# Inverse key lengths written block-diagonal by GpSimd and spread by one matmul; the attention mask added in four column tiles

## The chip, the cores and the metric

The kernel is one program on the 8 cores of a Trainium2 chip, written engine by engine with semaphores. Each core has a matmul engine (PE, with its weight loads PEld), a vector engine (DVE), a scalar engine (ACT), GpSimd (POOL) and the queue that starts DMAs (SP). No data pass between cores. The metric is the device time of the slowest core, in microseconds (us).

## The reference, cut to what matters

A transformer stack is run twice with the same weights, before and after one attention over whole sequences. The stack has 6 layers of local attention and a feed-forward part, 16 heads of 64 features, windows of 32 tokens. The part that the change touches is, for each head:

```
q = q / max(|q|, 1e-12) * q_scale      # lengths per token and head
k = k / max(|k|, 1e-12) * k_scale
q, k = rotary(q), rotary(k)
sim = 8 * q . k                        # 32 queries by 64 keys, own window and the one before
sim = where(mask, -huge, sim)          # the band, and no keys before the first window
attn = softmax(sim);  out = attn @ v
```

Four sequences of 512 tokens lie on eight cores, two cores to a sequence. The first stack is computed whole by both; of the second each computes what its own 352 tokens need.

## The kernel before, in words

Features or channels lie on partitions, tokens on the free axis. The program runs 24 **steps**: a step is a layer and a chunk of tokens. In the first stack (steps 0 to 11) each layer has two chunks of 256 tokens, that is two tiles of 128. In the second (steps 12 to 23) the first chunk has 256 or 224 tokens (two tiles) and the second 128 (one tile). Each step is four **groups** g = 0 to 3 of four heads, so there are 96 **units** (u = 4 * step + g). What is called the first chunk of a layer is an even step, the second an odd one.

For one unit the work goes round the engines like this (lines are those of the kernel before):

- PE projects keys and queries (L453, L454, L456), 12 matmuls, and sums their squares to rows (L401) in 32-column tiles of the array: the partition of a row tells window q = 0 to 3 of its tile and head half.
- DVE clamps the squared lengths (L1093). ACT guesses the inverse root by Ln and Exp (L808, L810). DVE corrects the guess by a Newton step of three instructions (L941, L944, L947); the last writes `inv_rows`. For the keys `inv_rows` holds [128 partitions = 4 windows x 32, tiles x 32 tokens].
- PE spreads the inverse key lengths to the features, `spread_keys` (L391): one matmul for each window q, with the 128x128 float32 weights `row_sel[:, q, :]`, which pick the rows of that window. They write columns of `p_ksp` in PSUM. The trace counts a float32 matmul as two PE instructions, so the four are x8.
- DVE multiplies the rotated keys by it (L1052, `k_normed`); ACT and DVE place the result in `khat` (L791, L1065).
- GpSimd adds the rotary terms (L1312 for keys, L1318 for queries, `k_rotated` and `q_rotated`), scales scores (L1299), normalises probabilities (L1305) and splits weights (L1356).
- PE makes the scores one unit later, `scores`: first a bf16 matmul of the 128x128 identity with the mask over 512 columns (256 for one tile) starts the PSUM bank (L497), then 16 matmuls of 256 columns in 32-column tiles (8 for one tile) are added (L503). DVE takes row maxima (L1116) and subtracts them (L1030).
- Heads (L481, L486), output projection (L571), mean (L577), layer norm and feed-forward (L601, L612) of earlier units stand between.

The order of work is written out by hand: each engine has for each g a list of calls, and a semaphore wait in front of each. An engine does its list strictly in order. In PE's list `spread_keys(u)` stands last in g = 0 and 1, before `heads(u - 2)` in g = 2, and between `gates_and_values()` (L601) and `down()` (L612) in g = 3. The next thing behind it in g = 0 and 1 is the projection of the next unit. On DVE, behind `inv_rows` come the maxima (g = 0 and 3) or the query terms (L1039, g = 1 and 2).

Of the kernel before, what the change touches and what calls it, by code (L numbers as in the profile page):

```python
# [27 lines left out]
P = 128  # L28
# [117 lines left out]
def macaron(nc, x_t, w_qk, w_v, w_o, w_1, w_2, vec, rot, rot2, mask, ident, a_w, sel, spread_sel, roles, out):  # L146
    with ExitStack() as ctx:
# [3 lines left out]
        def sem(name):  # L151
# [20 lines left out]
        head_sel = sb("head_sel", [P, WIN])  # L172
        mean_w = sb("mean_w", [P, P])
        row_sel = sb("row_sel", [P, WPT, P])


        xs = sb("xs", [P, 2, CT], F32R)
# [12 lines left out]
        guess = sb("guess", [P, 2, CTL * WIN])  # L190
        newton = sb("newton", [P, 2, 2, CTL * WIN])
        inv_rows = sb("inv_rows", [P, 2, CTL * WIN])
        inv_q = sb("inv_q", [P, 2, CTL, WIN])
        ln_log = sb("ln_log", [P, TILES * WIN])
        ln_guess = sb("ln_guess", [P, TILES * WIN])
# [55 lines left out]
        summed, clamped, logged, guessed, rooted, q_turned = (  # L251
            sem(s) for s in ("summed", "clamped", "logged", "guessed", "rooted", "q_turned"))
        newtoned, ln_newtoned = sem("newtoned"), sem("ln_newtoned")
        spread_k, k_norm, keys_set, keys_set_too = sem("spread_k"), sem("k_norm"), sem("keys_set"), sem("keys_set_too")
        scored, maxed, shifted, scaled, expd = sem("scored"), sem("maxed"), sem("shifted"), sem("scaled"), sem("expd")
        rows_summed, sums_inverted, normed = sem("rows_summed"), sem("sums_inverted"), sem("normed")
# [16 lines left out]
        out_stored = sem("out_stored")  # L273

        block = ctx.enter_context(nc.Block())
        STATES, CONSTS, CASTS, CONSTS_SET, CLEARED = 2 * 16, 7 * 16, 2, 4, 3

        def has(g, back, prev, cur):

# [101 lines left out]
        def _(pe):  # L381
# [61 lines left out]
            def body(n, prev, cur):  # L443
                for g in range(GROUPS):
# [46 lines left out]
                    def scores(v):  # L491

                        m, gv = divmod(v, GROUPS)
                        qr = q_rotated[:, v % 2, :, :]
                        width = GH * 2 * WIN
                        bank = pS[v % 2]
                        mm(bank[:, 0:TL[m] * width], identity16[:], mask16[:, MASK_OF[m], 0:TL[m] * width],  # L497
                           start=True, stop=False, skip_group_check=True)
                        for j in range(TL[m]):
                            for ab in range(2):  # L500
                                for q in range(min(WPT, WINS[m] - WPT * j)):
                                    w = WPT * j + q
                                    last = mm(bank[WIN * q:WIN * (q + 1), j * width:(j + 1) * width],  # L503
                                              qr[:, ab, WIN * w:WIN * (w + 1)],
                                              khat[:, gv, ab, :, WIN * w:WIN * (w + 2)],
                                              start=False, stop=(ab == 1), skip_group_check=True)
                        last.then_inc(scored, 1)
# [42 lines left out]

                    def spread_keys(v):

                        pe.wait_ge(rooted, v + 1)
                        need(pe, k_norm, v)
                        spread(inv_rows[:, 1, :], p_ksp, lambda q: with_window(v // GROUPS, q)).then_inc(spread_k, 1)

                    def masked_scores(v):

# [371 lines left out]
        def _(dve):  # L930
# [4 lines left out]
            v.memset(eps[:], LN_EPS * ROOT_UP ** 2).then_inc(consts_set, 1)  # L935
            dve.wait_ge(state_in, STATES)
            dve.wait_ge(consts_set, CONSTS_SET)

            def newton_root(root, first, square, work, done, count, bound, at_least):

# [59 lines left out]
            def body(n, prev, cur):  # L1000
                for g in range(GROUPS):
# [94 lines left out]
                    def root_lengths():  # L1096
                        used = TL[n] * WIN
                        dve.wait_ge(guessed, u + 1)
                        need(dve, spread_k, u)
                        need(dve, q_turned, u)  # L1100
                        newton_root(inv_rows[:, :, 0:used], guess[:, :, 0:used], norm2[:, :, 0:used],
                                    (newton[:, 0, :, 0:used], newton[:, 1, :, 0:used]), newtoned, u + 1, ALU.max, NORM_EPS ** 2)\
                            .then_inc(rooted, 1)
# [178 lines left out]
        def _(pool):  # L1282
            tt = nc.gpsimd.tensor_tensor

            def body(n, prev, cur):
                for g in range(GROUPS):
# [27 lines left out]
                    def rotate_queries():  # L1314
# [3 lines left out]
                        tt(q_rotated[:, u % 2, :, 0:t], q_terms[:, 0::2, 0:t], q_terms[:, 1::2, 0:t], ALU.add)\  # L1318
                            .then_inc(q_rot, 1)

                    if g == 0:
                        if prev:
                            scale_scores(u - 2)
                            normalise_probs(u - 2)
                        if cur:
                            rotate_keys()
                            split_weights()
                            rotate_queries()
                    elif g == 1:
                        if prev:  # L1330
                            scale_scores(u - 2)
                            normalise_probs(u - 2)
                        if cur:
                            rotate_keys()
                            split_weights()
                            rotate_queries()
                    elif g == 2:
                        if cur:
                            scale_scores(u - 2)
                            normalise_probs(u - 2)  # L1340
                            rotate_keys()
                            split_weights()
                            rotate_queries()
                    else:
                        if cur:
# [2 lines left out]
                            rotate_keys()  # L1348
                            split_weights()
                            rotate_queries()  # L1350

            def split_low(k, part):

# [1 line left out]
                high, low = (split_part(part)[:, i, :] for i in range(2))  # L1355
                tt(low, raw_part(part), high.bitcast(F32), ALU.subtract).then_inc(w_low, 1)  # L1356

            for buf in (khat, band, band_past):
                nc.gpsimd.memset(buf[:], 0.0).then_inc(cleared, 1)
            pool.wait_ge(cleared, CLEARED)  # L1360
            for part in SPLIT_ORDER:
                split_low(0, part)
            emit(body, 0)
# [88 lines left out]
```

## Time and profile before

| | |
|---|---|
| median of 2 runs | 1348.56 us (1344.52 and 1352.59) |
| the profiled execution | 1342.91 us |
| span of its slowest core (core 1) | 1341.1 us |
| busy PE, PEld | 1133.4 us (85%), 828.0 us (62%) |
| busy DVE, ACT, POOL | 967.0 (72%), 845.8 (63%), 497.3 us (37%) |
| mean granted clock of PE, core 1 | 0.873 of 2.4 GHz |

Busy time says which engine does much; it does not say what the end waits for. For that the chain of waits is read: it goes back from the last instruction, at each step to what released it. The timeline shows an instruction group's start, its length, and in brackets how long its engine stood idle before it and which instruction ended that ("issue" is none that the profile shows). Ends of PE instructions are modelled.

### The profile page before, as it was taken

How to read it: one execution, taken by the hardware profiler on the slowest of the kernel's cores; microseconds unless marked ns; L12 is line 12 of the kernel's file. 1: busy time of each engine (PE TensorE's matmuls, PEld its weight loads, DVE VectorE, ACT ScalarE, POOL GpSimd, SP SyncE). 2: the span in 40 equal slices, each digit the busy share in tenths (PEclk: the TensorE clock that was granted, in tenths of full speed). 3: DMA queues.
4: the chain of work that ended last, by engine and by line, in shares of the span. 5: the costliest groups of instructions: out<-in, count | busy, mean ns of one | idle time of the engine just before them, and what ended most of it. 6: DMA issues, size and time to landing. Idle time of an engine off the chain costs nothing.

```text
span 1341.1 us, 29618 instructions; the slowest of 8 cores (1329.1 to 1341.1 us)
## 1 busy us (share of the span) xinstructions
PE 1133.4 (85%) x11042; PEld 828.0 (62%) x11042; DVE 967.0 (72%) x2122; ACT 845.8 (63%) x1912; POOL 497.3 (37%) x463
## 2 busy tenths in 40 slices
PE   3789988988988988888867789988988889899896
PEld 2556666666666665665544566666666666676674
DVE  3897787887797888789513685786766876957862
ACT  2667586685775775877622475586666766757663
POOL 5453343444434444435200342443332443433320
PEclk9898898998998998999878787888877997968876
DMA  7200210210110120021100110210210210300000
GB/s 227 53 12 1 56 41 1 56 41 1 53 45 2 32 56 11 2 63 34 64 0 1 52 45 1 56 41 1 56 41 2 57 41 14 80 6 5 13 2 6
DMA packets 65469, 46.04 MB, mean 34 GB/s; under 512 B 52016, under 2 KB 53808, under 8 KB 65072
## 3 DMA queue, kind: packets, MB, share of 16 engines
q1 hardware_dynamic: 65328, 44.15, 12.4%
q8 instruction: 90, 1.47, 0.4%
q14 instruction: 51, 0.42, 0.1%
HBM read 37.67 MB, written 0.18 MB: 28 GB/s over the span
## 4 chain that ended last, share of the span: by engine, by line
PE 48%; DVE 23%; ACT 17%; issue 10%; DMA 1%; DVEq 1%; SPq 0%; ACTq 0%
PE psum L486 11%; PE psum L391 5%; DVE q_terms L1039 5%; PE psum L571 4%; PE psum L481 4%; PE psum L503 4%; PE psum L453 4%; PE psum L456 3%; PE psum L601 3%; ACT band L777 3%; ACT band L769 3%; PE psum L454 3%; DVE newton L944 3%; PE psum L401 2%; DVE k_terms L1039 2%
## 5 line engine op out<-in xcount | busy, mean ns | idle before, releaser
L486 PE MATMUL psum<-band,V 128*64 128x128 f32 (+2 forms) x1344 | 201.0, 331 | 25.0 <-ACT band L777 19.1
L1305 POOL TENSOR_TENSOR probs<-probs,inv_sum 128x512 f32<-128x512 f32 (+1 forms) x96 | 89.8, 935 | 305.2 <-DVE inv_sum L1009 305.2
L503 PE MATMUL psum<-khat,q_rotated 128*32 128x256 f32 x2608 | 175.9, 402 | 0.0
L1312 POOL TENSOR_TENSOR k_rotated<-k_terms 128x512 f32<-128x512 f32 (+2 forms) x96 | 107.0, 1114 | 181.5 <-DVE k_terms L1039 181.0
L791 ACT ACTIVATE khat<-k_normed 32x512 f32<-32x512 f32 (+2 forms) x192 | 108.0, 562 | 90.7 <-DVE k_normed L1052 88.4
L1318 POOL TENSOR_TENSOR q_rotated<-q_terms 128x512 f32<-128x512 f32 (+2 forms) x96 | 107.4, 1119 | 148.6 <-DVE q_terms L1039 148.6
L391 PE MATMUL psum<-inv_rows,row_sel 128*128 128x64 f32 (+1 forms) x768 | 106.8, 284 | 62.5 <-DVE inv_rows L947 62.4
L486 PEld LDWEIGHTS psum<-band,V 128*64 128x64 f32 x1344 | 129.1, 155 | 45.2 <-ACT band L777 23.3
L391 PEld LDWEIGHTS psum<-inv_rows,row_sel 128*128 128x128 f32 x768 | 97.4, 197 | 96.3 <-DVE inv_rows L947 91.5
L1299 POOL TENSOR_TENSOR probs<-probs,inv_q 128x512 f32<-128x512 f32 (+1 forms) x96 | 94.5, 984 | 136.7 <-DVE probs L1030 136.7
L1039 DVE SCALAR_TENSOR_TENSOR k_terms<-psum,vecs,rotary 128x512 f32<-128x512 f32 (+2 forms) x192 | 118.3, 657 | 35.6 <-ACT squares L797 35.6
L453 PE MATMUL psum<-xs,wqk_split 128*128 128x256 f32 (+2 forms) x384 | 131.0, 341 | 13.5 <-ACT xs L735 11.5
L797 ACT ACTIVATE squares<-psum 128x512 f32<-128x512 f32 (+2 forms) x192 | 97.4, 527 | 47.6 <-PE psum L456 45.9
L456 PE MATMUL psum<-xs,wqk_split 128*128 128x256 f32 (+2 forms) x384 | 124.1, 323 | 2.7 <-DVE xs L968 2.0
L454 PE MATMUL psum<-xs,wqk_split 128*128 128x256 f32 (+2 forms) x384 | 122.9, 320 | 0.0
L503 PEld LDWEIGHTS psum<-khat,q_rotated 128*32 128x32 f32 x2608 | 79.6, 114 | 68.0 <-issue 27.2
L1039 DVE SCALAR_TENSOR_TENSOR q_terms<-psum,vecs,rotary 128x512 f32<-128x512 f32 (+2 forms) x192 | 118.3, 657 | 0.4 <-issue 0.2
L769 ACT ACTIVATE band<-probs_t 32x256 f32<-32x256 f32 (+1 forms) x288 | 109.5, 380 | 6.9 <-DVE probs_t L1018 1.5
L777 ACT ACTIVATE band<-probs_t 32x256 f32<-32x256 f32 (+1 forms) x288 | 109.6, 380 | 3.4
L453 PEld LDWEIGHTS psum<-xs,wqk_split 128*128 128x128 f32 x384 | 88.2, 230 | 21.1 <-issue 20.0
L1065 DVE COPY khat<-k_normed 32x512 f32<-32x512 f32 (+2 forms) x192 | 94.2, 491 | 2.2
L456 PEld LDWEIGHTS psum<-xs,wqk_split 128*128 128x128 f32 x384 | 89.5, 233 | 4.9 <-DVE xs L968 4.5
(128 smaller groups left out, 2269.7 us busy)
## 6 DMA issues: line engine op xcount, KB each, us to landing
wqk<-w_qk_dram SPq DMA_DIRECT2D x48, 256.0 KB, 5.4
wv<-w_v_dram SPq DMA_DIRECT2D x12, 512.0 KB, 6.3
wo<-w_o_dram SPq DMA_DIRECT2D x12, 512.0 KB, 4.3
khat<-khat SPq DMA_DIRECT2D x48, 128.0 KB, 2.4
rotary<-rot_dram SPq DMA_DIRECT2D x2, 2048.0 KB, 10.7
w<-w_dram SPq DMA_DIRECT2D x12, 341.0 KB, 4.6
w<-w_dram SPq DMA_DIRECT2D x12, 192.0 KB, 3.0
V<-mask_dram SPq DMA_DIRECT2D x1, 768.0 KB, 6.1
```

Of the source, the lines that this page charges most:

```text
L391: last = mm(by_window[:, 0:tiles_of(q), q, :], row_sel[:, q, :], rows[:, 0:tiles_of(q) * WIN], start=True, stop=True)
L453: mm(out, high, xs[:, 0, 0:TOK[n]], start=True, stop=False)
L454: mm(out, low, xs[:, 0, 0:TOK[n]], start=False, stop=False)
L456: last = mm(out, high, xs[:, 1, 0:TOK[n]], start=False, stop=True)
L486: last = mm(p_heads[rows_out, pair, P * j:P * j + wide], V[:, m % 3, j, feat:feat + DH], band[:, j, h, 0:wide], start=(j == 0 and not has_ ...
L503: last = mm(bank[WIN * q:WIN * (q + 1), j * width:(j + 1) * width], qr[:, ab, WIN * w:WIN * (w + 1)], khat[:, gv, ab, :, WIN * w:WIN * (w ...
L769: run(band[rows, 0:nj, :, WIN * q:WIN * (q + 1)], probs_t[rows, 0:nj, :, 1, :], ACT.Copy)
L777: last = run(band[WIN * (q - 1):WIN * q, 0:nj, :, WIN * q:WIN * (q + 1)], probs_t[rows, 0:nj, :, 0, :], ACT.Copy)
L791: last = run(khat[rows, gw, :, h, WIN:WIN + TOK[m]], k_normed[rows, :, 0:TOK[m]], ACT.Copy)
L1039: last = v.scalar_tensor_tensor(out=dst[:, half::2, 0:TOK[n]], in0=src[:, half, 0:TOK[n]].unsqueeze(1).to_broadcast([P, 2, TOK[n]]), scala ...
L1312: tt(k_rotated[:, :, 0:t], k_terms[:, 0::2, 0:t], k_terms[:, 1::2, 0:t], ALU.add).then_inc(k_rot, 1)
L1318: tt(q_rotated[:, u % 2, :, 0:t], q_terms[:, 0::2, 0:t], q_terms[:, 1::2, 0:t], ALU.add)\
```

## The change

One new POOL instruction per unit writes `inv_by_window`: [128, 4 windows, tiles x 32], a copy of the key part of `inv_rows` for each window with zeros in the rows of the other windows. It is a product with `own_window`, a 0/1 table set at the start. One matmul then spreads it with the 128x128 weights `any_row_sel`, the sum of the four `row_sel`. It has 256 columns for two tiles and 128 for one. PE waits for POOL (`windowed`) where it waited for DVE (`rooted`). The identity matmul of the mask becomes four matmuls with 32 columns of the identity each, one for each 32-column tile of the array.

```diff
+        any_row_sel = sb("any_row_sel", [P, P])
+        own_window = sb("own_window", [P, WPT])
+        inv_by_window = sb("inv_by_window", [P, WPT, CTL * WIN])
...
                     def scores(v):
...
-                        mm(bank[:, 0:TL[m] * width], identity16[:], mask16[:, MASK_OF[m], 0:TL[m] * width],
-                           start=True, stop=False, skip_group_check=True)
+                        for q in range(WPT):
+                            mm(bank[WIN * q:WIN * (q + 1), 0:TL[m] * width], identity16[:, WIN * q:WIN * (q + 1)],
+                               mask16[:, MASK_OF[m], 0:TL[m] * width], start=True, stop=False, skip_group_check=True)
...
                     def spread_keys(v):
 
-                        pe.wait_ge(rooted, v + 1)
+                        pe.wait_ge(windowed, v + 1)
                         need(pe, k_norm, v)
-                        spread(inv_rows[:, 1, :], p_ksp, lambda q: with_window(v // GROUPS, q)).then_inc(spread_k, 1)
+                        tl = TL[v // GROUPS]
+                        mm(p_ksp.rearrange("p (j q t) -> p q j t", q=WPT, t=WIN)[:, :, 0:tl, :], any_row_sel[:],
+                           inv_by_window[:, :, 0:tl * WIN].rearrange("p q (j t) -> p q j t", t=WIN),
+                           start=True, stop=True).then_inc(spread_k, 1)
...
# DVE, once, before the first layer norm:
+            v.reduce_sum(any_row_sel[:], row_sel[:].rearrange("p q m -> p m q"), AX_X).then_inc(consts_cast, 1)
...
                     def root_lengths():
                         used = TL[n] * WIN
                         dve.wait_ge(guessed, u + 1)
-                        need(dve, spread_k, u)
+                        need(dve, windowed, u)
...
# GpSimd:
+                    def window_rows():
+                        used = TL[n] * WIN
+                        pool.wait_ge(rooted, u + 1)
+                        need(pool, spread_k, u)
+                        tt(inv_by_window[:, :, 0:used], inv_rows[:, 1, 0:used].unsqueeze(1).to_broadcast([P, WPT, used]),
+                           own_window[:].unsqueeze(2).to_broadcast([P, WPT, used]), ALU.mult).then_inc(windowed, 1)
...
-            for buf in (khat, band, band_past):
+            for buf in (khat, band, band_past, own_window):
                 nc.gpsimd.memset(buf[:], 0.0).then_inc(cleared, 1)
             pool.wait_ge(cleared, CLEARED)
+            for q in range(WPT):
+                nc.gpsimd.memset(own_window[WIN * q:WIN * (q + 1), q:q + 1], 1.0).then_inc(own_set, 1)
+            pool.wait_ge(own_set, WPT)
```

On PE, in g = 2 of step 0: the sums of squares, the mask, the scores of the unit before, the spread, the first of the heads. Before:

```order
L401 MATMUL psum<-squares,head_sel 32x64 x16
L497 MATMUL psum<-mask,identity 128x512
L503 MATMUL psum<-khat,q_rotated 32x256 x16
L391 MATMUL psum<-inv_rows,row_sel 128x2x32 x4
L486 MATMUL psum<-band,V 64x160
```

And in the changed kernel:

```order
L405 MATMUL psum<-squares,head_sel 32x64 x16
L502 MATMUL psum<-mask,identity 32x512 x4
L508 MATMUL psum<-khat,q_rotated 32x256 x16
L561 MATMUL psum<-inv_by_window,any_row_sel 128x4x2x32
L490 MATMUL psum<-band,V 64x160
```

The places are the same; the mask is now in tiles of 32 partitions like its neighbours, and the spread is one matmul.

On POOL, the changed kernel, units g = 2 (from its key terms on) and g = 3 of step 1, with the first instruction of step 2 at the end (L1308 scales scores, L1314 normalises, L1321 and L1327 add key and query terms, L1376 splits weights, L1334 is the new one):

```order
L1321 TENSOR_TENSOR k_rotated<-k_terms 128x512
L1376 TENSOR_TENSOR wv_split<-wv,wv_split 128x512
L1334 TENSOR_TENSOR inv_by_window<-inv_rows,own_window 128x256
L1327 TENSOR_TENSOR q_rotated<-q_terms 128x512
L1308 TENSOR_TENSOR probs<-probs,inv_q 128x512
L1314 TENSOR_TENSOR probs<-probs,inv_sum 128x512
L1321 TENSOR_TENSOR k_rotated<-k_terms 128x512
L1376 TENSOR_TENSOR wv_split<-wv,wv_split 128x512
L1327 TENSOR_TENSOR q_rotated<-q_terms 128x512
L1334 TENSOR_TENSOR inv_by_window<-inv_rows,own_window 128x256
L1308 TENSOR_TENSOR probs<-probs,inv_q 128x512
```

The new instruction stands ahead of the query terms in g = 1 and 2 and behind them in g = 0 and 3, which is the order in which DVE makes `q_terms` and `inv_rows` in those groups. The other POOL instructions keep their order.

## Rows read from the trace of the kernel before

**Rows 1.** The page, part 4: shares of the chain that ended last.

```profile
PE 48%; DVE 23%; ACT 17%; issue 10%; DMA 1%; DVEq 1%; SPq 0%; ACTq 0%
```

**Rows 2.** The chain in order of time, layer from 454 us; start us, us, what.

```profile
454.82 1.10 PE psum L391 x8
...
463.57 0.23 PE psum L497
...
465.67 1.03 PE psum L391 x8
```

**Rows 3.** Timeline, second chunk, g = 0; start, us, instruction [idle before <-releaser].

```profile
608.96 1.32 POOL L1318 TENSOR_TENSOR q_rotated<-q_terms 128x512 f32<-128x512 f32 x1
609.19 1.24 DVE L944 SCALAR_TENSOR_TENSOR newton<-norm,newton 128x128 f32<-128x128 f32 x1
...
610.46 0.29 DVE L947 SCALAR_TENSOR_TENSOR inv_rows<-newton,guess 128x128 f32<-128x128 f32 x1
...
610.67 0.68 DVE L1116 TENSOR_REDUCE row_max<-psum 128x8 f32<-128x512 f32 x1
...
610.81 1.10 PE L391 MATMUL psum<-inv_rows,row_sel 128*128 128x64 f32 x8 [1.55 <-DVE inv_rows L947]
...
611.72 0.36 PE L453 MATMUL psum<-xs,wqk_split 128*128 128x256 f32 x1
...
612.00 0.68 DVE L1052 TENSOR_TENSOR k_normed<-k_rotated,psum 128x512 f32<-128x512 f32 x1
...
612.16 1.04 POOL L1299 TENSOR_TENSOR probs<-probs,inv_q 128x512 f32<-128x512 f32 x1 [1.89 <-DVE probs L1030]
```

**Rows 4.** POOL groups by shape: operation, tile, shapes xcount | busy us, mean ns.

```profile
L1305 POOL TENSOR_TENSOR probs<-probs,inv_sum 128x512 f32<-128x512 f32 x72 | 75.1, 1043 | 220.3 <-DVE inv_sum L1009 220.3
...
L1312 POOL TENSOR_TENSOR k_rotated<-k_terms 128x256 f32<-128x256 f32 x24 | 17.5, 729 | 24.1 <-DVE k_terms L1039 24.1
...
L1305 POOL TENSOR_TENSOR probs<-probs,inv_sum 128x256 f32<-128x256 f32 x24 | 14.7, 612 | 84.9 <-DVE inv_sum L1009 84.9
```

**Rows 5.** Timeline, first chunk, g = 2: mask, scores, mean, spread.

```profile
581.86 0.39 PE L497 MATMUL psum<-mask,identity 128*128 128x512 bf16 x1
...
582.17 1.45 PEld L503 LDWEIGHTS psum<-khat,q_rotated 128*32 128x32 f32 x32 [0.23 <-issue]
...
583.76 0.29 DVE L944 SCALAR_TENSOR_TENSOR newton<-norm,newton 128x128 f32<-128x128 f32 x1
584.04 0.70 PE L577 MATMUL psum<-z_shift,mean_w 128*128 128x256 f32 x2
...
584.58 1.00 PE L391 MATMUL psum<-inv_rows,row_sel 128*128 128x64 f32 x8
```

**Rows 6.** Timeline, first chunk, g = 1: PE late for the inverse lengths.

```profile
570.91 0.29 DVE L947 SCALAR_TENSOR_TENSOR inv_rows<-newton,guess 128x128 f32<-128x128 f32 x1
...
571.62 1.10 PE L391 MATMUL psum<-inv_rows,row_sel 128*128 128x64 f32 x8
```

**Rows 7.** PE timeline, g = 2 (second chunk) and g = 3 (first).

```profile
598.79 1.54 PE L612 MATMUL psum<-hidden,w 128*128 128x256 f32 x6 [0.20 <-DVE hidden L1156]
...
633.58 1.60 PE L391 MATMUL psum<-inv_rows,row_sel 128*128 128x64 f32 x8 [1.28 <-DVE inv_rows L947]
635.76 0.41 PE L481 MATMUL psum<-band_past,V 32*64 32x32 f32 x2 [0.58 <-ACT band L777]
```

**Rows 8.** Timeline, second stack, one tile, g = 1.

```profile
900.34 1.08 PE L391 MATMUL psum<-inv_rows,row_sel 128*128 128x32 f32 x8 [1.51 <-DVE inv_rows L947]
```

**Rows 9.** Busy by stretch: us, PE, PEld, DVE, ACT, POOL, granted clock, DMA.

```profile
635.00:640.00 5.00, 4.42 (x19) 3.09 (x18) 3.57 (x8) 1.11 (x3) 2.24 (x2) 0.50 0.00 0
640.00:645.00 5.00, 5.00 (x33) 4.10 (x31) 1.47 (x5) 1.89 (x5) 0.44 (x1) 0.57 0.00 0
```

**Rows 10.** All cores: span and mean granted clock of two.

```profile
core 1: 1341.1 us, clock 0.873
core 3: 1329.1 us, clock 0.883
```

More of the change, by code:

```diff
@@ L253, in macaron @@
         newtoned, ln_newtoned = sem("newtoned"), sem("ln_newtoned")
+        windowed, own_set = sem("windowed"), sem("own_set")
         spread_k, k_norm, keys_set, keys_set_too = sem("spread_k"), sem("k_norm"), sem("keys_set"), sem("keys_set_too")
@@ L275, in macaron @@
         block = ctx.enter_context(nc.Block())
-        STATES, CONSTS, CASTS, CONSTS_SET, CLEARED = 2 * 16, 7 * 16, 2, 4, 3
+        STATES, CONSTS, CASTS, CONSTS_SET, CLEARED = 2 * 16, 7 * 16, 3, 4, 4
         def has(g, back, prev, cur):
@@ L1328, in body @@
                             rotate_queries()
+                            window_rows()
                     elif g == 1:
@@ L1335, in body @@
                             split_weights()
+                            window_rows()
                             rotate_queries()
@@ L1342, in body @@
                             split_weights()
+                            window_rows()
                             rotate_queries()
@@ L1350, in body @@
                             rotate_queries()
+                            window_rows()
             def split_low(k, part):
```

## The prediction

> **What bounds the kernel now.** I read four views in this order. The page's chain of waits first: no engine bounds the kernel. PE has 48% of the chain, DVE 23%, ACT 17% [rows 1], so an instruction is worth what it moves on that chain, not what it is busy. Then the chain in order of time, to see where it touches the two places that change. It goes through a spread of inverse key lengths 32 times (of 96 units) and through a mask matmul 24 times; one of each kind stands in [rows 2]. Then the timeline around those places, which tells whether PE stood waiting for `inv_rows` or came late, and what stands behind. Last the granted clock by stretch and by core.
>
> What the timeline shows of the 96 units: in g = 0 PE always waits, as at 610.81, 1.55 us idle and started 0.06 us after `inv_rows` ended at 610.75 [rows 3]. In g = 1 of the two-tile first chunks it mostly comes late: `inv_rows` ends at 571.20, the spread starts at 571.62 [rows 6]. In g = 2 what follows the spread waits for ACT's `band` anyway: the spread starts at 633.58, the heads at 635.76 [rows 7]. In g = 3 what follows, `down`, waits for DVE's `hidden` [rows 7]. In the one-tile chunks of the second stack PE waits in g = 0 and 1 [rows 8].
>
> **The spread.** Removed are four float32 matmuls, eight PE instructions: 1.10 us from start to end, and the next instruction starts 0.91 us after the first (610.81 to 611.72) [rows 3]. Added is one float32 matmul of 256 columns. The trace has one of the same shape and weights' size, the mean of L577: 0.70 us to its end, and the next starts after 0.54 us (584.04 to 584.58) [rows 5]. So with two tiles PE goes on 0.37 us earlier after the start and the result is there 0.40 us earlier. With one tile there are still eight instructions of 32 columns before, at 0.91 / 8 = 0.114 us each, and two now: six fewer, 0.68 us.
>
> Added on the way is the POOL product. Its nearest row is the product with an operand broadcast, L1305 with 256 elements: 0.61 us; the sum of two full operands, L1312, takes 0.73 us, and 512 elements 1.04 us [rows 4]. From 1.04 at 512 and 0.61 at 256 elements, 128 elements come to about 0.40 us, an estimate. The hand-over from DVE to POOL is 0.08 us (`k_normed` and the shifted scores: DVE's L1030 ends at 612.08, L1299 starts at 612.16) [rows 3]; from POOL to PE no row has it, I take the 0.06 us of DVE to PE, bounds 0 and 0.1. So PE starts 0.08 + 0.61 + 0.06 = 0.75 us after `inv_rows` instead of 0.06: 0.69 us later with two tiles, 0.48 us with one. The POOL queue adds nothing: in every unit POOL is idle when `inv_rows` ends, and its next instruction comes after the new one would be done, because it needs `q_terms` or the shifted scores that DVE makes later. In [rows 3] `q_rotated` ends at 610.28 and L1299 starts at 612.16.
>
> The sum by place, as change of the chain:
> - g = 0, two tiles, first chunks (12 units, all on the chain): PE restarts 0.69 - 0.37 = 0.32 us later. 12 x 0.32 = +3.8.
> - g = 0, second chunks of the first stack (6): the chain goes over DVE's maxima to `k_normed` at 612.00, with the spread's end at 611.91 and some 0.04 us to hand over, so it is tied. 0.69 - 0.40 - 0.05 = 0.24 us each: +1.4.
> - g = 1, first chunks (6 on the chain): the start moves from 0.42 to 0.75 us after `inv_rows`, then 0.37 is saved: -0.04 each; one of them is so late that it gains the whole 0.37, and so does one g = 2 unit at the second stack's start. Together -1.0.
> - One tile, g = 0 and 1 (12): 0.48 - 0.68 = -0.20 each: -2.4.
> - g = 2 and g = 3 elsewhere: nothing. The added 0.69 us lie under the wait for `band` (635.76, while PE would be free again at 633.58 + 0.69 + 0.54 = 634.81) and for `hidden`. `k_normed` stands there behind other DVE work that ends later; were it gone, each would cost the 0.3 us of g = 0.
>
> **The mask.** The scores' first weights are loaded 0.31 us after the mask starts, with 0.23 us of that idle [rows 5]. 512 columns at 2.4 GHz are 0.21 us. As tiles like the scores' own the four masks stream beside each other for 0.21 us, and the weights behind them can be loaded meanwhile. I take 0.13 us each as gained, about the 0.10 us between 0.31 and 0.21 and a little for the change before the mask; bounds: 0.31 us if it vanishes, and a loss of 3 x 0.21 = 0.64 us if the four run one after another. 24 are on the chain; in 5 of them (g = 1) the spread behind now waits for POOL, so 19 x 0.13 = -2.5.
>
> The Trainium skill, TensorEngine Tiling (Array Packing), Tiling Modes, Key Properties, says that a change of tiling mode drains the engine, and tiles of one mode run in parallel. The 0.23 us of idle PEld agrees. By that rule a mask between sums of squares and scores would lose both drains, 2 x 0.23 us; 19 x 0.46 = 9 us in place of 2.5, which is a rival below.
>
> **The rest.** `any_row_sel` is one reduction of 512 elements on DVE at the start, 0.68 us by the maxima's row [rows 3], ahead of the first layer norm, mostly under the loads: +0.3, bounds 0 and 0.7. The four small memsets and the changed semaphore in `root_lengths` cost nothing: `windowed` of the unit before is long there.
>
> Sum: 3.8 + 1.4 - 1.0 - 2.4 - 2.5 + 0.3 = -0.4 us. The profiled execution took 1342.91 us, its span is 1341.1; the median of the two runs is 1348.56, but the three executions are 1342.91, 1344.52 and 1352.59, with 1344.52 in the middle. On that scale I forecast **1344 us**.
>
> **The rivals.**
> - Drains count (a gain). If both changes of mode around a mask cost 0.23 us, and the g = 0 restart is not what binds, the sum is -9 - 1.0 - 2.4 + 0.3, -12 us: 1332. For it: the idle PEld. Against: in g = 0 and 1 the mask stands behind V's 128x128 matmuls, so that a change remains.
> - PE's work counts as such (a larger gain). PE loses 72 x 0.37 + 24 x 0.68 = 43 us of issue and 96 x 0.13 = 12 us of masks; half of it on the end gives 1316, all of it 1289. Against: PE has under half of the chain, and waits for `inv_rows` in most g = 0 and 1 units.
> - POOL costs more, by its price or by DVE. A product as long as 512 elements' would add 0.43 us at 18 units of g = 0, +8 us. Or DVE is held: L944 takes 0.29 us when POOL is idle [rows 5] but 1.24 us when L1318 runs, and ends 0.15 us behind it [rows 3]. If the instruction behind `inv_rows` (the maxima, or the query terms) were held like that for 0.5 us in 36 units of g = 0 and 1 with two tiles, +18 us. Together 1352 to 1362. Against: the maxima read PSUM, and L1116 and L1039 elsewhere keep their length beside POOL. The Trainium skill, SBUF — State Buffer, Who interferes with whom, has DVE and GpSimd block each other fully where DVE has two SBUF inputs or a 2-port mode; the trace agrees for L944. By that rule the maxima and the query terms are free, and this rival falls away.
> - The four masks run one after another: 24 x 0.64 = +15, 1359. Then the change does not do what it says. Against: the scores' 32 instructions of 32 columns run side by side.
> - **The clock falls more often (the other side).** PE idles longer before the spread in g = 0, 1.55 + 0.69 us plus the shorter spread behind, and does less. After such a gap, in g = 2 of a second chunk, the clock is 0.50 from 635 on and 0.57 to 645 [rows 9], so 1.2 GHz for nearly 10 us. That loss, (0.50 x 5 + 0.43 x 5) / 1341 = 0.0035 of mean clock, is worth 4.2 us by the two cores whose clocks differ by 0.010 and spans by 12.0 us [rows 10]. It decides from seven more such falls on (29 us). In the 12 g = 0 places of the first stack: +50, 1394; in six of them +25, 1369. For it: these are the places where the wait grows. Against: 1.5 us of idle there leaves the clock whole in every layer of the first stack.
>
> **How the numbers follow.** Chances: forecast 0.46, drains 0.14, PE's work 0.08, POOL dearer or DVE held 0.16, masks serial 0.04, clock with up to six falls 0.07, with more 0.05. The range 1328 to 1364 takes in the first two and the fourth and fifth with the bounds of the unknown prices (masks to -7, hand-over to +0.04 x 18), and leaves out PE's work and the clock, 0.20. Within 2% of the time before, 1322 to 1375, about what a measurement of this kernel can tell from no change, lie all but PE's work and the many falls. Faster by over 2%: 0.08, slower by over 2%: 0.06, within: 0.86.
>
> **What would show it.** The new POOL group at 0.61 us a piece with two tiles and no POOL instruction late behind it; PE starting some 0.75 us after `inv_rows` in g = 0; one spread of x2 with the next start 0.54 us later; the maxima still 0.68 us; the scores' weights starting about 0.2 us after the mask, without 0.23 us of idle; the chain in g = 0 through the POOL product, which it does not touch today; mean clock within 0.01 of 0.873. Wrong would make it: PE idle in g = 0 growing into falls of the clock, masks of x4 taking 0.8 us, a gain in units where PE waited.

## The result: 0.9% slower, and the profile after

The changed kernel takes 1357.21 us (median of 28 runs), the kernel before 1343.31 us in the runs shared with it (27). The ratio is 1.009, 95% interval 1.007 to 1.0109: slower, by 12 us by the ratio and 14 by the medians. (Medians are of all executions; ratios and intervals leave out those in which the cores of one die ran slower.) 1344 was forecast, as no change. The measured time lies in the range of 1328 to 1364, but the direction is missed: the sum said -0.4 us.

The page of the changed kernel, profiled execution 1356.16 us: its chain, and the granted clock of PE in 40 slices.

```profile
span 1354.4 us, 29239 instructions; the slowest of 8 cores (1338.3 to 1354.4 us)
...
PEclk9898998898998998889868797777988867988876
...
PE 43%; ACT 17%; DVE 17%; issue 13%; POOL 8%; DMA 1%; SPq 0%; DVEq 0%; POOLq 0%; ACTq 0%
```

The chain now goes through POOL for 8%, which [rows 1] did not have at all. That alone could be read as the loss. The timeline of a g = 0 place says otherwise (fourth layer of the first stack, second chunk; lines are the changed kernel's: L956 is the old L947, L561 the new spread, L457 the projection, L1061 `k_normed`).

```profile
404.30 0.29 DVE L956 SCALAR_TENSOR_TENSOR inv_rows<-newton,guess 128x128 f32<-128x128 f32 x1
404.51 0.68 DVE L1125 TENSOR_REDUCE row_max<-psum 128x8 f32<-128x512 f32 x1
...
404.68 0.61 POOL L1334 TENSOR_TENSOR inv_by_window<-inv_rows,own_window 128x256 f32<-128x256 f32 x1 [0.56 <-DVE inv_rows L956]
...
405.34 1.22 PE L561 MATMUL psum<-inv_by_window,any_row_sel 128*128 128x256 f32 x2 [2.19 <-POOL inv_by_window L1334]
406.00 0.78 PE L457 MATMUL psum<-xs,wqk_split 128*128 128x256 f32 x1
...
406.60 0.69 DVE L1061 TENSOR_TENSOR k_normed<-k_rotated,psum 128x512 f32<-128x512 f32 x1 [0.68 <-PE psum L561]
```

PE starts 0.75 us after `inv_rows` (404.59 to 405.34), as forecast, POOL takes 0.61 us and starts at once, the maxima keep their 0.68 us. But PE has stood idle for 2.19 us instead of 1.55 [rows 3], and this spread takes 1.22 us where the reading of L577 gave 0.70: from 405.0 to 408.4 us the granted clock was at its lower level, 1.2 GHz. The stretches around it, with the granted clock in the third last column:

```profile
396.00:401.00 5.00, 5.00 (x73) 4.02 (x72) 3.21 (x7) 3.93 (x8) 1.73 (x2) 0.79 0.68 198
401.00:406.00 5.00, 2.81 (x30) 1.68 (x22) 4.82 (x8) 4.08 (x11) 3.73 (x4) 0.90 0.29 66
406.00:411.00 5.00, 5.00 (x43) 4.20 (x45) 3.57 (x9) 3.39 (x7) 1.77 (x2) 0.76 0.02 3
```

The clock fell from 2.4 to 1.2 GHz within the gap (the 0.79 of the first line is an earlier fall), and fell again at the same place of the next layer, where PE resumes at 513.7 us. Core 1 of the kernel before resumes there at 504.8 us and had 1.00 around it:

```profile
510.00:515.00 5.00, 2.51 (x17) 1.69 (x10) 4.66 (x8) 3.22 (x8) 3.73 (x4) 0.92 0.32 67
515.00:520.00 5.00, 5.00 (x61) 4.02 (x60) 3.85 (x9) 4.00 (x8) 1.61 (x3) 0.74 0.02 5
```

```profile
500.00:505.00 5.00, 3.47 (x49) 1.75 (x39) 4.93 (x9) 4.83 (x12) 3.81 (x3) 1.00 0.34 64
505.00:510.00 5.00, 4.87 (x64) 4.04 (x67) 4.61 (x10) 3.38 (x8) 1.41 (x2) 1.00 0.06 19
```

(The first fence is the changed kernel's core 3, the second core 1 of the kernel before. The kernel before has such falls too, at fewer places; the count stands further down.) Four of the eight cores of the changed kernel, span and mean clock:

```profile
core 0: 1353.0 us, clock 0.860
core 1: 1341.3 us, clock 0.866
core 2: 1339.6 us, clock 0.871
core 3: 1354.4 us, clock 0.859
```

The core at 0.871 takes 1339.6 us; before, a core at 0.873 took 1341.1 [rows 10]. In the other executions on record cores of the changed kernel at 0.875 took 1333 to 1337 us; the one at 0.875 of the kernel before took 1336.0. At equal clock the two kernels take the same time within 3 us. The mean clock over the eight cores of the profiled executions fell from 0.877 to 0.866, and the mean span rose from 1335 to 1345 us.

The mask did what was forecast, and more. Its four matmuls run beside each other, the scores start 0.22 us after (400.07 to 400.29, before 0.32), and their weights follow the mask's with no idle time, where [rows 5] had 0.23 us. The mask also starts beside the last matmul of the sums of squares (L405), for which it waited before. (PE, then PEld.)

```profile
400.07 0.38 PE L502 MATMUL psum<-mask,identity 128*32 128x512 bf16 x1
...
400.08 0.22 PE L405 MATMUL psum<-squares,head_sel 128*32 128x64 f32 x1
...
400.10 0.41 PE L502 MATMUL psum<-mask,identity 128*32 128x512 bf16 x3
400.29 1.95 PE L508 MATMUL psum<-khat,q_rotated 128*32 128x256 f32 x32
```

```profile
400.02 0.10 PEld L502 LDWEIGHTS psum<-mask,identity 128*32 128x32 bf16 x1
...
400.11 1.65 PEld L508 LDWEIGHTS psum<-khat,q_rotated 128*32 128x32 f32 x31
```

### The profile page after: what moved, and what is told of

The parts are those of the page before. It is cut to its first block, busy times and chain, and to the rows that moved or that the text cites. A ratio compares the mean times of both kernels' runs of the same rounds, so it can differ in the third digit from the quotient of the medians.

```text
span 1354.4 us, 29239 instructions; the slowest of 8 cores (1338.3 to 1354.4 us)
## 1 busy us (share of the span) xinstructions
PE 1094.3 (81%) x10754; PEld 794.0 (59%) x10754; DVE 964.0 (71%) x2123; ACT 845.5 (62%) x1912; POOL 551.3 (41%) x564
## 4 chain that ended last, share of the span: by engine, by line
PE 43%; ACT 17%; DVE 17%; issue 13%; POOL 8%; DMA 1%; SPq 0%; DVEq 0%; POOLq 0%; ACTq 0%
PE psum L490 11%; PE psum L579 4%; PE psum L485 4%; PE psum L508 4%; PE psum L457 3%; ACT band L785 3%; ACT band L777 3%; PE psum L609 3%; DVE k_terms L1048 3%; PE psum L460 3%; PE psum L458 3%; DVE q_terms L1048 2%; ACT khat L799 2%; POOL wqk_split L1376 2%; PE psum L395 2%
## 5 line engine op out<-in xcount | busy, mean ns | idle before, releaser
L490 PE MATMUL psum<-band,V 128*64 128x128 f32 (+2 forms) x1344 | 211.2, 349 | 24.0 <-ACT band L785 17.4
L1314 POOL TENSOR_TENSOR probs<-probs,inv_sum 128x512 f32<-128x512 f32 (+1 forms) x96 | 89.8, 935 | 309.4 <-DVE inv_sum L1018 309.4
L1321 POOL TENSOR_TENSOR k_rotated<-k_terms 128x512 f32<-128x512 f32 (+2 forms) x96 | 106.9, 1114 | 185.3 <-DVE k_terms L1048 184.7
L490 PEld LDWEIGHTS psum<-band,V 128*64 128x64 f32 x1344 | 137.3, 165 | 48.7 <-ACT band L785 25.1
L561 PE MATMUL psum<-inv_by_window,any_row_sel 128*128 128x256 f32 (+1 forms) x192 | 65.7, 426 | 117.3 <-POOL inv_by_window L1334 117.2
L457 PE MATMUL psum<-xs,wqk_split 128*128 128x256 f32 (+2 forms) x384 | 140.2, 365 | 14.0 <-ACT xs L743 12.0
L460 PE MATMUL psum<-xs,wqk_split 128*128 128x256 f32 (+2 forms) x384 | 127.4, 332 | 2.6 <-DVE xs L977 2.2
L1308 POOL TENSOR_TENSOR probs<-probs,inv_q 128x512 f32<-128x512 f32 (+1 forms) x96 | 94.5, 984 | 83.1 <-DVE probs L1039 83.1
L458 PE MATMUL psum<-xs,wqk_split 128*128 128x256 f32 (+2 forms) x384 | 126.9, 331 | 0.0
L508 PEld LDWEIGHTS psum<-khat,q_rotated 128*32 128x32 f32 x2608 | 99.9, 115 | 44.5 <-issue 7.7
L1327 POOL TENSOR_TENSOR q_rotated<-q_terms 128x512 f32<-128x512 f32 (+2 forms) x96 | 107.5, 1120 | 37.0 <-DVE q_terms L1048 37.0
L561 PEld LDWEIGHTS psum<-inv_by_window,any_row_sel 128*128 128x128 f32 x192 | 30.6, 198 | 155.3 <-POOL inv_by_window L1334 154.2
L457 PEld LDWEIGHTS psum<-xs,wqk_split 128*128 128x128 f32 x384 | 92.6, 241 | 23.5 <-issue 21.6
L1334 POOL TENSOR_TENSOR inv_by_window<-inv_rows,own_window 128x256 f32<-128x256 f32 (+1 forms) x96 | 53.6, 559 | 111.0 <-DVE inv_rows L956 110.1
L460 PEld LDWEIGHTS psum<-xs,wqk_split 128*128 128x128 f32 x384 | 93.5, 244 | 4.0 <-DVE xs L977 4.0
```

Source lines behind the costliest of these rows:

```text
L457: mm(out, high, xs[:, 0, 0:TOK[n]], start=True, stop=False)
L458: mm(out, low, xs[:, 0, 0:TOK[n]], start=False, stop=False)
L460: last = mm(out, high, xs[:, 1, 0:TOK[n]], start=False, stop=True)
L490: last = mm(p_heads[rows_out, pair, P * j:P * j + wide], V[:, m % 3, j, feat:feat + DH], band[:, j, h, 0:wide], start=(j == 0 and not has_ ...
L1321: tt(k_rotated[:, :, 0:t], k_terms[:, 0::2, 0:t], k_terms[:, 1::2, 0:t], ALU.add).then_inc(k_rot, 1)
```

## The experiments

Three theories. CLOCK: the chain at equal clock is unchanged, and the loss is PE's granted clock, which falls in more stretches. WAIT: the wait for POOL costs by itself. MASK: the mask tiles cost by themselves. Ratios, with their 95% intervals, are against the kernel before on the same chip: its median is 1343.3 us for the change, and 1345.6 to 1345.9 us for e1 to e12. "Clock" and "half" are of the profiled execution, mean over its eight cores: the granted clock, and the us for which it stood at 1.2 GHz, counted from the clock records of the kept traces. The one profiled execution of the kernel before has 0.877 and 332 us.

| run | median us | ratio | clock | half |
|---|---|---|---|---|
| the change | 1357.2 | 1.009 (1.007 to 1.0109) | 0.866 | 363 |
| e1, spread alone | 1371.7 | 1.0207 (1.016 to 1.0253) | 0.839 | 408 |
| e2, mask alone | 1359.1 | 1.0092 (1.0064 to 1.0119) | 0.853 | 373 |
| e5, wait without saving | 1394.2 | 1.0369 (1.0339 to 1.0398) | 0.855 | 404 |
| e6, saving without wait | 1338.6 | 0.9921 (0.9891 to 0.9951) | 0.876 | 317 |
| e3, the change, g = 0 gaps filled | 1343.6 | 0.9989 (0.9966 to 1.0011) | 0.879 | 324 |
| e4, before, g = 0 gaps filled | 1332.7 | 0.9906 (0.9869 to 0.9944) | 0.889 | 296 |
| e7, mask alone, g = 0 gaps filled | 1340.6 | 0.9963 (0.9943 to 0.9984) | 0.883 | 313 |
| e8, before, g = 0 and 2 filled | 1317.9 | 0.9792 (0.9768 to 0.9817) | 0.916 | 223 |
| e9, before, nearly all gaps filled | 1276.3 | 0.9482 (0.9452 to 0.9513) | 0.948 | 118 |
| e10, the change, the same | 1275.5 | 0.9482 (0.9455 to 0.951) | 0.955 | 117 |
| e11, spread alone, the same | 1277.5 | 0.9493 (0.9462 to 0.9525) | 0.948 | 119 |
| e12, mask alone, the same | 1273.9 | 0.9458 (0.9434 to 0.9482) | 0.958 | 107 |

The kernel before with nearly all gaps filled, e9, has 214 us less at half clock and is 69 us faster, so one us at half clock costs some 0.32 us (an estimate from these two). From this alone the change would lose 10 us (measured 12 to 14), e1 24 (26), e2 13 (13), e3 would gain 3 (2), e7 6 (5), e4 12 (13) and e8 35 (28). In e5 and e6 the chain changes too.

### The parts of the change alone

**e1**, the change with the mask as before:

```diff
-                        for q in range(WPT):
-                            mm(bank[WIN * q:WIN * (q + 1), 0:TL[m] * width], identity16[:, WIN * q:WIN * (q + 1)],
-                               mask16[:, MASK_OF[m], 0:TL[m] * width], start=True, stop=False, skip_group_check=True)
+                        mm(bank[:, 0:TL[m] * width], identity16[:], mask16[:, MASK_OF[m], 0:TL[m] * width],
+                           start=True, stop=False, skip_group_check=True)
```

> The POOL product and the single spread matmul of the change, with the mask as one 512-column matmul as before. Theory CLOCK (the chain at equal clock is unchanged, and the change costs time because PE's granted clock falls in more stretches: mean over the cores 0.866 against 0.8765): the loss sits with the spread, since that is where PE's work is taken away and its gap grows; some +9 to +14 us over the kernel before, mean clock near 0.867. Rival MASK (the four mask tiles are what costs): within 3 us of the kernel before, and the clock back at 0.876. Rival WAIT (the wait for POOL costs directly in g = 0): +10 us or more at an unchanged clock of 0.876.

Measured: 26 us slower, 1371.7, more than CLOCK's 9 to 14 and more than the whole change. WAIT's "+10 us or more" came in time, but not its unchanged clock. The profiled cores stand between 1350.8 us at 0.862 and 1380.5 us at 0.824, and 0.839 is the lowest of this kernel's executions (0.839 to 0.867). At equal clock no loss of this size is there: in other executions two cores at 0.875 took 1337.8 and 1338.8 us, those of the kernel before at 0.875 on this chip 1335.8 to 1338.5.

**e2**, the kernel before with the mask in four tiles (the same lines the other way round):

> The kernel before with the mask alone in four 32-column tiles. By the sum of the prediction -2.5 us. CLOCK: -3 to +2 us, clock within 0.002 of the kernel before. MASK: +10 us or more.

Measured: 13 us slower. So MASK's number came, and CLOCK's was missed; but the clock fell as well, to 0.853. Why a shorter mask can lengthen a gap, the trace shows. Second chunk, g = 0, the kernel before and then e2: from the sums of squares to the next matmul behind the scores it is 2.81 us before and 2.57 now. What is saved PE stands idle, since `inv_rows` comes no earlier: 1.78 us instead of 1.55 [rows 3].

```profile
605.49 0.69 PE L401 MATMUL psum<-squares,head_sel 128*32 128x64 f32 x32
...
608.30 0.50 PE L467 MATMUL psum<-wv_split,xs 128*128 128x512 f32 x1
```

```profile
622.29 0.68 PE L401 MATMUL psum<-squares,head_sel 128*32 128x64 f32 x31
...
624.86 0.50 PE L467 MATMUL psum<-wv_split,xs 128*128 128x512 f32 x1
...
627.60 1.10 PE L391 MATMUL psum<-inv_rows,row_sel 128*128 128x64 f32 x8 [1.78 <-DVE inv_rows L948]
```

The two parts lose 26 and 13 us alone and 14 together. Fixed costs of instructions on a chain would add up; the time at half clock did not add up either (76, 41 and 31 us more).

**e5**, POOL in front, four matmuls kept (mask as before), against the change:

```diff
                         pe.wait_ge(windowed, v + 1)
...
-                        tl = TL[v // GROUPS]
-                        mm(p_ksp.rearrange("p (j q t) -> p q j t", q=WPT, t=WIN)[:, :, 0:tl, :], any_row_sel[:],
-                           inv_by_window[:, :, 0:tl * WIN].rearrange("p q (j t) -> p q j t", t=WIN),
-                           start=True, stop=True).then_inc(spread_k, 1)
+                        spread(inv_rows[:, 1, :], p_ksp, lambda q: with_window(v // GROUPS, q)).then_inc(spread_k, 1)
...
                         need(dve, windowed, u)
+                        need(dve, spread_k, u)
```

> The POOL product stands in front and PE waits for it, but the four old spread matmuls are kept and read inv_rows: the wait without the saving. WAIT: 18 places of g = 0 with two tiles x 0.69 and 12 of one tile x 0.48, up to +18 us, at an unchanged clock. CLOCK: the same +12 to +18 of chain and on top a lower clock if the length of the gap is what lowers it (to 0.867, +9 more, some 1370); if it is the amount of PE work that counts, the clock stays at 0.875.

Measured: 48 us slower at a clock of 0.855. A wait without a saving does cost on the chain, so WAIT has a part here, but its 18 us are not enough. The 72 us more at half clock are worth some 23 by the estimate above; 7 us are left over. PE does all its old work here, so a drop in its work is not needed for the clock to fall more often: the longer gaps did it.

**e6**, one matmul of a constant tile, no POOL product, mask as before, against the kernel before. The keys are then scaled by a constant instead of their lengths, so the output is not the reference's; only the time counts:

```diff
                         pe.wait_ge(rooted, v + 1)
                         need(pe, k_norm, v)
-                        spread(inv_rows[:, 1, :], p_ksp, lambda q: with_window(v // GROUPS, q)).then_inc(spread_k, 1)
+                        tl = TL[v // GROUPS]
+                        mm(p_ksp.rearrange("p (j q t) -> p q j t", q=WPT, t=WIN)[:, :, 0:tl, :], any_row_sel[:],
+                           inv_by_window[:, :, 0:tl * WIN].rearrange("p q (j t) -> p q j t", t=WIN),
+                           start=True, stop=True).then_inc(spread_k, 1)
...
-            for buf in (khat, band, band_past):
-                nc.gpsimd.memset(buf[:], 0.0).then_inc(cleared, 1)
+            for buf in (khat, band, band_past, inv_by_window):
+                nc.gpsimd.memset(buf[:], 0.001 if buf is inv_by_window else 0.0).then_inc(cleared, 1)
```

> One spread matmul of the new shape that reads a constant tile; no POOL product, PE waits for inv_rows as before. So the keys are scaled by a constant and not by their lengths. The saving without the wait. By the chain alone -0.5 us at 18 places of g = 0 with two tiles and -0.6 at 18 with one tile, about -15 us, 1328. CLOCK: the mean clock falls below 0.876 because PE does 43 us less, and gives back part, so 1328 to 1343. WAIT: the full -15 at an unchanged clock.

Measured: 1338.6 us, 7 us faster in the median, 11 us by the ratio. The time is in CLOCK's range, but the reason it gave is missed: the clock did not fall, it stays at 0.876. The unchanged clock is WAIT's, but its 1328 us is missed by 10, so at an unchanged clock the shorter spread gave less on the chain than the 15 us that both theories took. PE does as little as in e1 but waits no longer than before. From e6 to e1, one POOL product in front of the spread, the time rises by 33 us; 0.69 us at 18 places and 0.48 at 12 are 18.

### The gaps filled

The direct test gives PE something to do in its gaps. The result is written to the score bank that is free and overwritten by the next mask; nobody reads it. (The cut is in the form that e8 has; e3, e4 and e7 have the same matmuls written out in `spread_keys`.)

```diff
+            def fill(v, times):
+                need(pe, shifted, v - 1)
+                for _ in range(times):
+                    mm(pS[v % 2][:, 0:P], mean_w[:], identity[:], start=True, stop=True)
...
                     def spread_keys(v):
+                        if v % GROUPS == 0 and TL[v // GROUPS] > 1:
+                            fill(v, 5)          # 8 in the changed kernel
```

**e3**, so filled, the change:

> The changed kernel, and in PE's gap before the spread of g = 0 (chunks of two tiles, 18 places) eight more float32 matmuls of 128 columns into a PSUM bank that is free, whose results nobody reads. They take some 1.8 us, and PE is idle for some 2.2 us there, so on the chain they are nothing. CLOCK: the falls behind g = 0 (8.7 a core in the first stack, against 4.6 before the change) mostly go, the time at half clock comes down by 30 us or more a core, and with 0.3 to 0.4 us of span for each us at half clock the kernel gains 10 to 15 us over the changed one: 1342 to 1348. WAIT: no gain, 1355 or more.

**e4**, the kernel before:

> The kernel before with five such matmuls in the same 18 gaps (1.1 us in a gap of 1.5). CLOCK: 4.6 falls and 23 us at half clock behind g = 0 in the first stack go, with some in the second: 8 to 12 us less, 1332 to 1336. WAIT: 1344, no change.

**e7**, the kernel before with the mask tiles:

> The kernel before with the mask in four tiles and the five matmuls in the g = 0 gaps. The four tiles alone cost 0.9%. CLOCK: that loss is a lower clock behind g = 0 (20 us at half clock against 5 in the second chunks), so with the gap filled the loss goes: within 3 us of the kernel before with the gap filled, or better by the 2.5 us that the chain gives. MASK (the tiles cost by themselves): 10 us slower than that.

e3 gains 13.6 us by doing more, within CLOCK's 1342 to 1348; WAIT's "no gain" is out. e4 gains 13 us on the kernel before, where PE's work was only added to, at the top of the expectation. So the filling gives both kernels the same, and e3 stays 11 us behind e4: the loss of the change is not gone. At the 12 filled places of the first stack no fall is left in either. What e3 stands longer at half clock, 324 us against 296, lies elsewhere, most of it in the second stack. e7 gains 18 us over e2, but stays 8 us behind e4, near MASK's 10 and not within CLOCK's 3: with only g = 0 filled the mask tiles still lose. It stands at half clock for 17 us more than e4, worth some 5 us; whether the rest is clock too, e12 has to tell.

**e8** fills g = 2 of second chunks too, where the clock fell in more than 11 of the 12 layers of a core in the mean:

```diff
+                        if v % GROUPS == 2 and CHUNK[v // GROUPS]:
+                            fill(v, 4)
...
                         if prev:
+                            if cur and CHUNK[n]:
+                                fill(u, 3)
                             mean()
                         if cur:
                             spread_keys(u)
+                            if CHUNK[n]:
+                                fill(u, 3)
                             heads(u - 2)
```

> The kernel before with the five matmuls in the g = 0 gaps and, in g = 2 of second chunks, three before the mean, four before the spread and three before the heads. There the clock falls in all 12 layers for some 10 us (120 us at half clock a core). CLOCK: if these gaps are what lowers it, most of the 120 us come back at full speed, at 0.3 to 0.4 us each: 30 us or more, near 1300 with the gain of g = 0. WAIT: no change or slower, since PE has more to do.

Measured: 1317.9, 28 us faster than the kernel before and 15 faster than e4, where 30 or more had been expected. The 116 us that e4 stood at half clock behind these places are gone, but some 43 us came back at others, mostly in the second stack behind g = 1 and g = 3. In the stretches of the filled place the clock stays up where [rows 9] had 0.50 and 0.57 (the g = 2 of the last layer of the first stack):

```profile
610.00:615.00 5.00, 4.25 (x34) 3.78 (x34) 4.84 (x13) 4.04 (x11) 1.45 (x2) 1.00 0.00 0
615.00:620.00 5.00, 5.00 (x44) 4.02 (x42) 3.30 (x8) 1.58 (x5) 1.04 (x1) 1.00 0.00 0
```

### The chain alone, at a clock that stays

The last four have the same fillings and further ones, three matmuls before the heads of g = 3, and with one tile two in g = 0 and four in g = 1. With the change's spread the gaps before it are longer and get three more in g = 0 with two tiles and in g = 2, and one more in g = 1.

```diff
                         if prev:
                             down()
                         if cur:
+                            if prev:
+                                fill(u, 3)
                             heads(u - 2)
```

**e9**, the kernel before:

> The kernel before with unread matmuls in nearly every long gap of PE: g = 0 (five, or two with one tile), g = 1 with one tile (four), g = 2 of second chunks (three, four, three) and before the heads of g = 3 (three). CLOCK: behind g = 3 and g = 1 of the second stack some 100 us a core still stood at half clock with the g = 0 and g = 2 gaps filled; a third of that comes back where it goes away: 1317.9 down to 1290 to 1310. It is also the base for the next three, at a clock that the gaps no longer move.

**e10**, the change:

> The changed kernel with the same gaps filled (three more matmuls in the gaps before the spread, which the wait for POOL has made longer). CLOCK: with the clock held in both, only the chain is left, and by the sum of the prediction the change is worth -0.4 us on it: within 5 us of the kernel before with its gaps filled. WAIT (the wait for POOL is a loss of its own): 9 to 14 us slower than that, as without the fillings.

**e11**, the spread alone:

> The POOL product and the single spread alone, with the gaps filled. Without fillings this one was 26 us slower than the kernel before. CLOCK: +2 us by the spread's terms of the sum (3.8 + 1.4 - 1.0 - 2.4 + 0.3), so within 6 us of the kernel before with its gaps filled. WAIT: most of the 26 stays.

**e12**, the mask alone:

> The four mask tiles alone, with the gaps filled. Without fillings 13 us slower. CLOCK: -2.5 us by the sum, so within 5 us of the kernel before with its gaps filled. MASK: the loss of about 10 us stays, as between e7 and e4 (8 us), where only g = 0 was filled.

Measured, against e9's 1276.3 us: the change -0.9, the spread alone +1.2, the mask alone -2.4. The prediction's terms are -0.4, +2.1 and -2.5. The losses of 14, 26 and 13 us are gone. WAIT and MASK expected them to stay. Each ratio has some 0.3% on either side, 4 us, and a difference of two of them some 6 us. So these runs rule out that the losses are costs on the chain, and do not confirm the single terms. e9 itself came 14 us below its expectation of 1290 to 1310. PE still waits in front of the spread in g = 0 (0.2 to 0.4 us in e9, 0.5 to 0.7 in e10, medians of the first stack), so the filling did not take the place off the chain; and by the page 9% of e10's chain go through POOL, none of e9's, at the same time. That share was no loss. The clock of four cores of e10:

```profile
core 0: 1272.7 us, clock 0.950
core 1: 1268.1 us, clock 0.953
core 2: 1264.7 us, clock 0.958
core 3: 1265.0 us, clock 0.959
```

In the timeline of e10 at a g = 0 place (L451 is the filling) PE's wait is cut to 0.47 us, and the spread takes its 0.70 us:

```profile
541.71 1.95 PE L451 MATMUL psum<-identity,mean_w 128*128 128x128 f32 x16
544.13 0.70 PE L573 MATMUL psum<-inv_by_window,any_row_sel 128*128 128x256 f32 x2 [0.47 <-POOL inv_by_window L1352]
```

e9 to e12 all beat both kernels by 5%, with the same output.

## Why the prediction was wrong

**Right: the pieces at full clock.** POOL at 0.61 us (398 ns with one tile, the estimate said 0.40), the hand-overs, PE's start 0.75 us after `inv_rows`, no DVE instruction held beside the new POOL product. By the Trainium skill, SBUF — State Buffer, section Who interferes with whom, a DVE instruction with at most one input in SBUF, outside the 2-port modes, does not contend with GpSimd. The trace agrees: the maxima took 0.68 us beside L1334. These are the POOL groups by shape:

```profile
L1334 POOL TENSOR_TENSOR inv_by_window<-inv_rows,own_window 128x256 f32<-128x256 f32 x72 | 44.1, 612 | 80.8 <-DVE inv_rows L956 79.9 <-PE psum L508 0.9
L1334 POOL TENSOR_TENSOR inv_by_window<-inv_rows,own_window 128x128 f32<-128x128 f32 x24 | 9.6, 398 | 30.2 <-DVE inv_rows L956 30.2
```

**Right, within what was measured: the sum on the chain.** With the gaps filled it was -0.9 us for -0.4, with some 6 us on either side. e6 is against it: the saving alone gave 7 to 11 us where the same prices give 15.

**The step that failed: that the clock stays.** The sum took all prices at the clock of the rows, and the clock appeared only as a rival with a chance of 0.12 for both its sizes. Its argument against was "1.5 us of idle there leaves the clock whole in every layer of the first stack". That was misread from the trace of the kernel before, even on core 1, where the rows come from. Two of its g = 0 places, and the stretches around them:

```profile
240.41 1.10 PE L391 MATMUL psum<-inv_rows,row_sel 128*128 128x64 f32 x8 [1.32 <-DVE inv_rows L947]
...
291.70 1.10 PE L391 MATMUL psum<-inv_rows,row_sel 128*128 128x64 f32 x8 [1.54 <-DVE inv_rows L947]
```

```profile
240.00:245.00 5.00, 4.59 (x25) 4.26 (x26) 4.58 (x11) 3.77 (x8) 1.04 (x1) 0.66 0.02 3
...
292.00:297.00 5.00, 5.00 (x37) 4.56 (x36) 4.62 (x10) 2.88 (x6) 1.49 (x2) 0.66 0.06 18
```

Counted on all eight cores, from the start of PE's wait to 5 us behind the start of the spread, the clock fell at 5.0 of the 12 g = 0 places of the first stack before the change (3 to 7 a core), and at 8.9 of them with it. PE's wait there grew from 1.54 to 2.47 us (median of the second chunks): by the 0.69 us of the POOL product and by 0.24 us, because the shorter mask lets PE arrive earlier. All places together, the time at half clock rose from 332 to 363 us a core, about as much in the second stack as in the first, and the rival looked at the first alone. The rival's price was good: 4.2 us for 9.3 us at half clock is 0.45 us for each, and 31 us more give 14. The loss lay between "no fall" and "six falls", +25 us, a case that was not worked out: a core has eight falls more than before (51 against 43), but they add only some 4 us each, where the rival took the 10 us of g = 2.

**Also failed: the mask's term.** It was taken as 0.13 us each. The traces show 0.10 us behind the mask (scores 0.22 us after it instead of 0.32) and 0.13 us ahead of it (it starts 0.03 us after the last of the sums of squares instead of 0.15; medians at full clock), together 0.23 us wherever sums of squares stand ahead. They do in 76 of 96 places, g = 0 among them, where the prediction had V's matmuls. And in g = 0 the saving shortens nothing, it lengthens the wait. Taken alone the mask tiles cost 13 us where the sum had -2.5; with the gaps filled they were at -2.4 (e12). The rival "drains count" was nearer in the size of the saving, but forecast 1332 from it and fell as well.

**What stays open.** e5 shows that longer waits with all the work kept bring more time at half clock, and the fillings show that with the gaps filled the loss is gone. That the length of a gap alone decides is not shown: in e6, with the waits as before, the clock fell at 0.9 of the 12 places instead of 5.0. Why the two parts together lose less than their sum, and less than the spread alone, is open too; the spread alone has its extra time at half clock nearly all in the second stack (250 us, 183 before, 201 with the whole change). On e2's chip some cores also stood at a granted clock near 0.81 for a time; a stretch of its core 1:

```profile
230.00:240.00 10.00, 9.29 (x54) 7.35 (x53) 6.25 (x16) 7.28 (x16) 2.08 (x2) 0.81 0.00 0
```

That lowers its mean clock somewhat, and e1's, so their clocks are not worth three digits; the kernel before had a mean of 0.872 on that chip. The column "half" leaves such stretches out and still has e1 and e2 above the kernel before. They do not explain the loss: e6 had them too, and gained.

## What to carry to other kernels

Where PE's mean granted clock is well under 1, count the falls of the clock behind the places where PE stands idle, on all cores, before pricing a change that makes such a wait longer or lets PE arrive at it earlier. Here waits of 1.3 to 1.5 us were already followed by falls at 5 of 12 places, and making them 0.2 to 0.9 us longer cost 12 to 26 us, though the chain at equal clock was the same. Compare cores and runs at equal clock, or by their time at half clock, to tell the two apart. A wait that can't be closed can be filled: unread matmuls into a free bank, short enough to end before the wait does, made this kernel 5% faster, far more than either part of the change could.

## What the runs showed of the hardware

Unread matmuls in the waits brought the mean clock from 0.877 to 0.948, the time at 1.2 GHz from 332 to 118 us a core and the time from 1345.6 to 1276.3 us; filling only the g = 0 waits of two-tile chunks, 1.3 to 1.6 us long, gave 13 us of this. Cores that run the same instructions differ: the clock of the kernel before fell at 3 to 7 of the 12 g = 0 places of its first stack, depending on the core. So one core's profile says little on how near to a fall a place stands. A 512-column mask matmul in four 32-column tiles, between matmuls in such tiles, took 0.23 us less of PE's time than one in a 128-column tile.
